# Attention and an int8 product on eight cores: x tiles in four loads, and the first int8 slots in two column blocks

## The chip, the cores and the metric

The kernel runs on all eight cores of one Trainium2 chip. Each core handles one of the eight sequences and no core talks to another. The metric is the device time of the slowest core, in microseconds (us). Before the change three runs took 3337.03, 3343.1 and 3344.38 us, median 3343.1. The engines are called TensorE (PE in the rows, its weight loads PEld), the vector engine (DVE), the scalar engine (ACT), POOL and SP. SP and POOL issue the transfers: SP all plain ones of the ramp and the attention and all transposing ones, POOL all that change the type (float32 or int8 to bf16) and those of the first int8 slots.

## The reference

```python
xn = _layernorm(x, axis=-1)                       # x: 8 sequences of 2048 x 4096, float32
q = (xn @ Wq.T + bq)                              # 32 heads of 128
k = (xn @ Wk.T + bk); v = (xn @ Wv.T + bv)        # 16 heads each, two query heads on one
scores = einsum(q, k) * 1/sqrt(32), causal; w = softmax(scores); attn = einsum(w, v)
# the int8 product, with the same xn
x_scales = max(abs(xn), axis=-1) / 127.0
x_int8 = clip(round(xn / x_scales), -128, 127)
y = einsum('mk,nk->mn', x_int8, w_int8)           # 2048 x 4096 x 4096 in each sequence
y = (y * matmul_out_scale[0]).astype(float16)
out = x + attn + y * weight_scale * x_scales(float16)
```

## The kernel before

A core holds the whole normalised x as bf16 in `xT`, 16 tiles of 128 rows, each transposed so that the contraction lies on the partitions. TensorE's work is an order written out by hand, and all other engines follow it by semaphores.

**The ramp.** For each of 16 tiles SP loads 128 x 4096 float32 of x (2 MB, `load_x`, L302) into one of three buffers; the load of tile tt waits for the normalisation of the tile that had the buffer before. The vector engine takes the statistics (`stats`, L731), the scalar engine and POOL normalise half each (L662, L434), TensorE transposes (`transpose_x`, L515) and the scalar engine copies back (`evac_x`, L653). Tile 0 alone comes in four loads of 512 KB (L374). Between transposes TensorE computes 48 pieces (`piece`, L619), each 32 matmuls of 128 columns for one of the three projections k, v and q of the first heads and one tile. The order of pieces is `PLAN` (L52): the first pieces, after tile 2's transposes, need all of weight block 0; block 1 is needed after tile 4, block 2 after tile 6. POOL issues a weight block in eight loads (`load_w`, L415; 256 KB of float32 that land as 128 KB of bf16): block 0 once x tile 0 is there, then four loads after its half of each normalisation.

**Slots.** From slot 12 on the order is in slots G, each with two halves (L638). A slot has 32 wide matmuls (or 128 narrow ones for v) of a projection, and between them the values of one attention item and the scores of another: 512 items, two a slot, to slot 267. An item's probabilities leave the scalar engine as bf16, SP transposes them with a transposing DMA (`transpose_p`, L352; `pt_big` up to 2048 columns, `pt_sm` up to 1024) and TensorE waits for that transpose before the values (L609). SP also stores each item's result to `s_at` in HBM. In slots up to about 241 x is read again, quantised, transposed by DMA and stored to `s_xqT` in HBM.

**The int8 product.** Slots 256 to 383 are f = 0 to 127: 8 column blocks nb of 512, and in each 16 row tiles tt (nb = f // 16, tt = f % 16). Its x operand is loaded from `s_xqT` into `xT` over the bf16 x (`load_xq`, L425: a tile is four loads of 256 KB). Even blocks have their weights in `W`, odd blocks in `W2`, which shares its place with `qT0`, the x buffers, `kT1`, `v1`, `qT1` and the probabilities and so is free only after attention. Block 0 of the int8 weights comes in 16 sub-loads (`load_sub`, L420; 256 KB landed), the last four, sub-block 1, only when slot 255 is done, since its place in `W` is in use until then (L478). The other blocks come in one load of 4 MB (L505, L509). For every f two strips of 256 KB, of x and of `s_at`, are loaded (`load_strips`, L270) and one is stored (`store_out`, L292), on POOL's queue for f below 12 and on SP's behind all its attention work for the rest. The vector engine finishes an f in four operations (`add_ffn`, L834); TensorE may start f + 2 only when the first of them, y, is done (L534).

**Order of transfers around the change.** POOL's loads are placed by `half_slot(G, half)` (L430), a wait for the scores of that half slot. Before the change: sub-block 0 in slots 252 and 253; xq tiles 0 to 3 in slots 253 to 255, 16 loads in six halves; sub-block 1 after slot 255; xq tiles 4 to 15 one a slot in slots 256 to 267; then block 1 into `W2`, and block 2 into `W` when slot 271 is done.

Of the kernel before, what the change touches and what calls it, by code (L numbers as in the profile page):

```python
# [66 lines left out]

def pj_at(G):

    return max(G - RAMP_SLOTS + 1, 0) + N_PIECES  # L70

# [24 lines left out]
def build_nc():  # L96
# [14 lines left out]
    with ExitStack() as es:  # L111
# [79 lines left out]
        sub1_ld = [semaphore(f"sub1_ld{i}") for i in range(4)]  # L191
# [78 lines left out]
        def load_strips(eng, f):  # L270
            nb, tt = f // NT, f % NT
            if f == 0:
                eng.wait_ge(pv_done, 480)
                eng.wait_ge(pj_free, pj_at(FFN0 - 5))
            ld = early_ld[f % 2] if f < F_EARLY else st_ld[f % 2]
            if 2 <= f < F_EARLY:
                eng.wait_ge(early_st[f % 2], 16 * (f // 2))
            elif f >= F_EARLY:
                eng.wait_ge(out_st[f % 2], 16 * ((f - F_EARLY) // 2 + 1))
            if tt == 0:  # L280
                g_last = 4 * (nb % 4) + 3
                n_last = 32 * g_last + 16 * (nb // 4) + 15
                for j in range(4):
                    eng.wait_ge(at_sto[j], at_ready(n_last))
            eng.dma_start(out=xst[f % 2][:],
                          in_=x[tt * 128:(tt + 1) * 128, nb * 512:(nb + 1) * 512]
                          ).then_inc(ld, 16)
            eng.dma_start(out=ast[f % 2][:],
                          in_=s_at[tt * 128:(tt + 1) * 128, nb * 512:(nb + 1) * 512]
                          ).then_inc(ld, 16)  # L290

        def store_out(eng, f):  # L292
            nb, tt = f // NT, f % NT
# [7 lines left out]
        def _(sp):  # L301
            def load_x(tt):  # L302
                if x_before(tt) >= 0:
                    sp.wait_ge(norm_done, x_before(tt) + 1)
                    if x_before(tt) >= 1:
                        sp.wait_ge(half_done, x_before(tt))
                sp.dma_start(out=x_in(tt),
                             in_=x[tt * 128:(tt + 1) * 128, :]).then_inc(x_ld[X_BUF[tt]], 16)
# [59 lines left out]
            def load_ws(nb):  # L368
                if nb >= 2:
                    sp.wait_ge(r_done, 16 * (nb - 1))  # L370
# [29 lines left out]
            for f in range(F_EARLY, NB * NT):  # L400
                store_out(sp, f - 2)
                if f % NT == 0 and f // NT + 1 < NB and f // NT >= 1:
                    load_ws(f // NT + 1)
# [9 lines left out]
        def _(gp):  # L413
# [6 lines left out]
            def load_sub(j, i, sem):  # L420
                src = wf[0].rearrange("p (j k m) -> p j k m", j=4, k=NK)
                gp.dma_start(out=W[:, j, 8 * i:8 * i + 8, :],
# [31 lines left out]
            for b in range(6, 64):  # L454
# [6 lines left out]
                for j in range(8):  # L461
# [3 lines left out]
                    if b >= 62 and j % 2 == 0:  # L465
                        load_sub(b - 60, j // 2, w_ld[b - 60])
            gp.wait_ge(pj_done, pj_at(slot_of(15, 2, 3)))
            for i in range(4):
                half_slot(FFN0 - 4 + i // 2, i % 2)
                load_sub(0, i, w_ld[0])  # L470
            for i in range(16):
                gp.wait_ge(pj_done, pj_at(slot_of(15, 3, 0)))
                hs = 3 * i // 8
                half_slot(FFN0 - 3 + hs // 2, hs % 2)
                load_xq(i // 4, i % 4)
                if i == 15:
                    load_strips(gp, 0)
            gp.wait_ge(pj_done, pj_at(FFN0 - 1))  # L478
            for i in range(4):
                load_sub(1, i, sub1_ld[i])  # L480
            for tt in range(4, NT):
                G = FFN0 - 4 + tt
                f = G - FFN0
                gp.wait_ge(pj_done, pj_at(slot_of(15, 3, tt // 4)))
                half_slot(G, 0)
                load_xq(tt, 0)
                load_xq(tt, 1)
                if 2 <= f < F_EARLY:
                    load_strips(gp, f)
                half_slot(G, 1)  # L490
                load_xq(tt, 2)
                load_xq(tt, 3)
                if f == 0:
                    load_strips(gp, 1)
                if 1 <= f < F_EARLY - 1:
                    store_out(gp, f - 1)
# [4 lines left out]
            for nb in range(1, NB):  # L501
                if nb % 2 == 1:
                    if nb >= 3:
                        gp.wait_ge(pj_done, pj_at(FFN0 + NT * (nb - 1) - 1))
                    gp.dma_start(out=W2[:].rearrange("p j k m -> p (j k m)"),  # L505
                                 in_=wf[nb]).then_inc(w2_ld, 16)
                else:
                    gp.wait_ge(pj_done, pj_at(FFN0 + NT * (nb - 1) - 1))
# [5 lines left out]
        def _(pe):  # L514
# [15 lines left out]
            def begin_slot(G):  # L530
# [9 lines left out]
                else:  # L540
                    f = G - FFN0
                    nb, tt = f // NT, f % NT
                    if nb == 0:
                        pe.wait_ge(xq_ld[tt], 64)
                    if tt == 0:
                        if nb == 0:
                            pe.wait_ge(w_ld[0], 128 * 31 + 64)
                            pe.wait_ge(w_ld[2], 128 + 64)
                            pe.wait_ge(w_ld[3], 128 + 64)
                        elif nb % 2 == 0:  # L550
                            pe.wait_ge(w_ld[0], 128 * 31 + 64 + 16 * (nb // 2))
                        else:
                            pe.wait_ge(w2_ld, 16 * (nb // 2 + 1))

            def quarter(G, qd):
# [11 lines left out]
                else:  # L567
                    nb, tt = (G - FFN0) // NT, (G - FFN0) % NT
                    wb = W if nb % 2 == 0 else W2
                    if nb == 0 and tt == 0:  # L570
                        pe.wait_ge(sub1_ld[qd], 16)
                    for k in range(8 * qd, 8 * qd + 8):
                        ins = pe.matmul(ps[:], xT[:, tt, k, :], wb[:, :, k, :],  # L573
                                        start=(k == 0), stop=(k == NK - 1))
# [155 lines left out]
        def _(v):  # L730
            def stats(tt):  # L731
                xt = x_in(tt)
                if tt >= 1:
                    v.wait_ge(x_ld[X_BUF[tt]], 16 * (x_turn(tt) + 1))
# [99 lines left out]
            def add_ffn(f):  # L834
                nb, tt = f // NT, f % NT
# [10 lines left out]
                if tt == 0:  # L846
# [93 lines left out]
```

## Time and profile before

| | |
|---|---|
| median of three runs | 3343.1 us |
| profiled execution: its time, its span | 3335.66 us, 3333.9 us |
| spans of the eight cores | 3313.6 to 3333.9 us |
| mean granted TensorE clock, lowest and highest core | 0.987, 0.992 |
| TensorE, vector, scalar, POOL busy | 96%, 56%, 26%, 11% |
| slices of TensorE in tenths (40 slices of 83 us) | 3, then 9 in all but slices 30 to 32, which have 8 |
| granted clock by slices | 7 in the first, 9 in all others |
| one x tile of 2048 KB, one of 512 KB: issue to landing | 10.5 us, 8.2 us |
| one DMA issue on POOL (`load_w`), on SP (`load_x`) | 0.53 us, 0.33 us |

The profile is one execution on the slowest core. The slices show where an engine has gaps; the waits by stretch show who was waited for; the chain follows the last instruction back through whatever released it. A busy share of the DMA engines over 1 means that packets overlap.

### The profile page before, as it was taken

What the parts mean: (1) busy time and instruction counts of PE and PEld (TensorE: products, weight loads), DVE (VectorE), ACT (ScalarE), POOL (GpSimd) and SP (SyncE); (2) the same over time, 40 slices, a digit from 0 to 9 for tenths busy, and PEclk for the clock granted to TensorE, in tenths of its full rate; (3) what the DMA queues carried; (4) which work ended last, traced back from release to release, by engine and by line L of the source; (5) the groups of instructions that cost most, each with busy time, mean ns of one, the idle gap of its engine ahead of it and who ended that gap; (6) DMA issues with size and microseconds to landing.
All of it is one profiled execution on the core that took longest, in us unless ns stands there. A gap on an engine that the chain in (4) does not pass through costs nothing.

```text
span 3333.9 us, 71020 instructions; the slowest of 8 cores (3313.6 to 3333.9 us)
## 1 busy us (share of the span) xinstructions
PE 3210.1 (96%) x25344; PEld 1896.1 (57%) x25344; DVE 1870.0 (56%) x3560; ACT 874.6 (26%) x1702; POOL 366.0 (11%) x653
## 2 busy tenths in 40 slices
PE   3999999999999999999999999999888999999999
PEld 2967567565665657567565665657343444444444
DVE  4746656656656656656656656655463444344444
ACT  4633233333333333233333233233220000000000
POOL 2211111111111111111111111111230000000000
PEclk7999999999999999999999999999999999999999
DMA  9658998988997988887998987988997354434433
GB/s 232 225 98 122 152 147 125 159 140 128 155 142 128 158 143 127 155 142 130 157 144 126 155 145 124 159 132 135 196 225 221 123 173 167 161 123 165 170 115 108
DMA packets 892693, 502.85 MB, mean 151 GB/s; under 512 B 677184, under 2 KB 810304, under 8 KB 889536
## 3 DMA queue, kind: packets, MB, share of 16 engines
q1 hardware_dynamic: 807472, 371.92, 52.6%
q0 software_dynamic: 84880, 126.39, 23.6%
q8 instruction: 213, 3.49, 0.5%
q14 instruction: 128, 1.05, 0.1%
HBM read 305.16 MB, written 83.89 MB: 117 GB/s over the span
## 4 chain that ended last, share of the span: by engine, by line
PE 86%; DMA 6%; DVE 3%; SPq 2%; issue 2%; ACT 0%; POOL 0%; DVEq 0%; ACTq 0%; POOLq 0%
PE pj_ps L565 35%; PE pj_ps L573 24%; PE pj_ps L561 10%; PE s_ps L596 7%; PE o_ps L614 7%; DMA pt_big<-p_big 3%; DVE ngm L813 2%; DMA W<-wqkv 1%; PE pj_ps L628 1%; PE tr_ps L526 1%; SPq L362 1%; PE e_ps L628 1%; DMA ast<-s_at 1%; SPq L323 1%; PE o_ps L628 1%
## 5 line engine op out<-in xcount | busy, mean ns | idle before, releaser
L565 PE MATMUL pj_ps<-xT,W 128*128 128x512 bf16 x5888 | 1330.8, 379 | 0.0
L565 PEld LDWEIGHTS pj_ps<-xT,W 128*128 128x128 bf16 x5888 | 572.2, 98 | 661.0
L573 PE MATMUL pj_ps<-W,xT 128*128 128x512 bf16 x4096 | 898.4, 382 | 15.0 <-DVE y L840 9.0
L813 DVE TENSOR_REDUCE ngm<-s_ps 128x1 f32<-128x128 f32 (+15 forms) x512 | 661.3, 1292 | 54.1 <-DVE s_ps L811 2.0
L573 PEld LDWEIGHTS pj_ps<-W,xT 128*128 128x128 bf16 x4096 | 402.6, 98 | 504.0 <-issue 30.0
L416 POOL DMA_DIRECT2D W<-wqkv x512 | 270.8, 533 | 1906.2 <-PE s_ps L596 1382.8
L703 ACT ACTIVATE p_big<-s_ps,ngm 128x1024 bf16<-128x1024 f32 (+7 forms) x256 | 189.5, 740 | 1035.4 <-DVE ngm L813 1000.3
L561 PE MATMUL pj_ps<-W,xT 128*128 128x128 bf16 x7680 | 448.3, 219 | 0.0
L561 PEld LDWEIGHTS pj_ps<-W,xT 128*128 128x128 bf16 x7680 | 437.5, 98 | 12.9
L596 PE MATMUL s_ps<-kT,qT 128*128 128x512 bf16 (+3 forms) x1280 | 320.1, 348 | 12.3 <-ACT p_big L703 11.2
L697 ACT ACTIVATE p_sm<-s_ps,ngm 128x128 bf16<-128x128 f32 (+7 forms) x256 | 189.5, 740 | 491.3 <-DVE ngm L813 451.6
L820 DVE TENSOR_TENSOR rst<-rsum 128x1 f32<-128x1 f32 x256 | 40.9, 160 | 448.4 <-PE o_ps L614 448.4
L708 ACT ACTIVATE p_big<-s_ps,ngm 128x1024 bf16<-128x1024 f32 x256 | 282.9, 1105 | 22.3 <-DMA pt_big<-p_big 21.8
L840 DVE TENSOR_SCALAR y<-pj_ps,mos_sb 128x512 f16<-128x512 f32 x128 | 95.9, 749 | 339.5 <-PE pj_ps L573 339.4
L614 PE MATMUL o_ps<-v,pt_big 128*128 128x128 bf16 x3200 | 224.1, 220 | 28.7 <-DMA pt_big<-p_big 28.4
L614 PEld LDWEIGHTS o_ps<-v,pt_big 128*128 128x128 bf16 x3200 | 198.6, 98 | 78.2 <-issue 32.4
L830 DVE SCALAR_TENSOR_TENSOR at_st<-o_ps,rcp,bvt 128x128 f32<-128x128 f32 x512 | 179.6, 351 | 92.2 <-DVE rcp L824 46.2
L824 DVE RECIPROCAL rcp<-rsum 128x1 f32<-128x1 f32 x256 | 41.9, 164 | 244.8 <-PE o_ps L614 242.5
L811 DVE TENSOR_TENSOR s_ps<-s_ps,cmask 128x128 f32<-128x128 f32 x512 | 150.0, 293 | 19.4 <-PE s_ps L596 13.4
L845 DVE TENSOR_TENSOR xst<-xst,ast 128x512 f32<-128x512 f32 x128 | 87.6, 684 | 120.1 <-DMA ast<-s_at 119.9
L596 PEld LDWEIGHTS s_ps<-kT,qT 128*128 128x128 bf16 x1280 | 109.0, 98 | 67.0 <-issue 20.1
L614 PEld LDWEIGHTS o_ps<-v,pt_sm 128*128 128x128 bf16 x1152 | 82.5, 98 | 46.1 <-issue 2.3
(74 smaller groups left out, 1487.9 us busy)
## 6 DMA issues: line engine op xcount, KB each, us to landing
W<-wqkv POOLq DMA_DIRECT2D x512, 128.0 KB, 4.1
s_at<-at_st SPq DMA_DIRECT2D x512, 64.0 KB, 3.4
Wf<-x SPq DMA_DIRECT2D x128, 256.0 KB, 3.9
out<-xst SPq DMA_DIRECT2D x118, 256.0 KB, 2.2
xst<-x SPq DMA_DIRECT2D x116, 256.0 KB, 2.9
ast<-s_at SPq DMA_DIRECT2D x116, 256.0 KB, 3.3
W<-wf POOLq DMA_DIRECT2D x7, 4096.0 KB, 14.2
x_t<-x SPq DMA_DIRECT2D x10, 2048.0 KB, 10.5
```

Source lines behind the costliest of these rows:

```text
L416: gp.dma_start(out=W[:, w_slot(b), 4 * j:4 * j + 4, :], in_=wqkv[b][:, j * 512:(j + 1) * 512].rearrange("p (k m) -> p k m", k=4)).then_inc ...
L561: ins = pe.matmul(ps[:, qd * 128:(qd + 1) * 128], xT[:, 4 * tc + qd, k, :], W[:, w_slot(4 * g + kind), k, :], start=(k == 0), stop=(k == N ...
L565: ins = pe.matmul(ps[:], W[:, w_slot(4 * g + kind), k, :], xT[:, 4 * tc:4 * tc + 4, k, :], start=(k == 0), stop=(k == NK - 1))
L573: ins = pe.matmul(ps[:], xT[:, tt, k, :], wb[:, :, k, :], start=(k == 0), stop=(k == NK - 1))
L596: ins = pe.matmul(s_ps[:, base + c0:base + c0 + cw], qT[head][:, qt * 128:(qt + 1) * 128], kT[g % 2][:, c0:c0 + cw], start=True, stop=True)
L614: ins = pe.matmul(o_ps[:, 0:128], src[:, j * 128:(j + 1) * 128], vv[g % 2][:, j, :], start=(j == order[0]), stop=(j == order[-1]))
L697: act.activation(p_sm[:, 0:nl], s_ps[:, 1024:1024 + nl], AF.Exp, bias=ngm[:, n % 4:n % 4 + 1], accum_out=rsum[:, n % 4, 1:2]).then_inc(exB ...
L703: act.activation(p_big[:, 1024:nl], s_ps[:, 1024:nl], AF.Exp, bias=ngm[:, n % 4:n % 4 + 1], accum_out=rsum[:, n % 4, 1:2]).then_inc(exB_do ...
L708: act.activation(p_big[:, 0:1024], s_ps[:, 0:1024], AF.Exp, bias=ngm[:, n % 4:n % 4 + 1], accum_out=rsum[:, n % 4, 0:1]).then_inc(exA_done, 1)
L811: v.tensor_tensor(dg, dg, cmask[:], ALU.add).then_inc(mk_done, 1)
L813: v.reduce_max(ngm[:, n % 4:n % 4 + 1], s_ps[:, base:base + nl], AXX, negate=True).then_inc(mx_done, 1)
L830: v.scalar_tensor_tensor(at_st[n % 4][:], o_ps[:, 0:128], rcp[:, n % 2:n % 2 + 1], bvt[g % 2][:], ALU.mult, ALU.add).then_inc(o_done, 1)
```

## The change

Three things. Each x tile after the first is loaded in four loads of 1024 columns. The first 32 int8 slots are reordered: f = 0 to 15 do tiles 0 to 7, in turn two tiles of block 0 and the same two of block 1; f = 16 to 23 do block 0 with tiles 12 to 15 and 8 to 11, f = 24 to 31 block 1 with the same. Until slot f = 15 block 1's weights (`W1`) lie in the place of x tiles 8 to 11 in `xT`; afterwards they are loaded again into `W2`, in 16 pieces between the loads of the late x tiles. Slot 256 works through its four column sub-blocks one after the other, the late one last. Loads of 256 KB by slot are then: 252 and 253 two each for sub-block 0; 253 and 254 four each for xq tiles 0 and 1; 255 eight for `W1`; 256 four for sub-block 1 and eight for `W1`; 257 and 258 four each; 259 to 266 two each; 267 four.

```diff
@@ -68,6 +68,25 @@
+LATE = [12, 13, 14, 15, 8, 9, 10, 11]
+def ffn_slot(f):
+    if f < 16:
+        return (f // 2) % 2, 2 * (f // 4) + f % 2
+    if f < 32:
+        return f // 8 - 2, LATE[f % 8]
+    return f // NT, f % NT
+def first_of_block(f):
+    return f in (0, 2) or f >= 32 and f % NT == 0
@@ -188,7 +207,8 @@
         w2_ld = semaphore("w2_ld")
-        sub1_ld = [semaphore(f"sub1_ld{i}") for i in range(4)]
+        sub1_ld = semaphore("sub1_ld")
+        w1_ld = semaphore("w1_ld")
         bn_done = semaphore("bn")
@@ -268,7 +288,7 @@
         def load_strips(eng, f):
-            nb, tt = f // NT, f % NT
+            nb, tt = ffn_slot(f)
             if f == 0:
@@ -277,7 +297,7 @@
                 eng.wait_ge(out_st[f % 2], 16 * ((f - F_EARLY) // 2 + 1))
-            if tt == 0:
+            if first_of_block(f):
                 g_last = 4 * (nb % 4) + 3
@@ -290,7 +310,7 @@
         def store_out(eng, f):
-            nb, tt = f // NT, f % NT
+            nb, tt = ffn_slot(f)
             st = early_st[f % 2] if f < F_EARLY - 2 else out_st[f % 2]
@@ -304,8 +324,10 @@
                         sp.wait_ge(half_done, x_before(tt))
-                sp.dma_start(out=x_in(tt),
-                             in_=x[tt * 128:(tt + 1) * 128, :]).then_inc(x_ld[X_BUF[tt]], 16)
+                for j in range(4):
+                    sp.dma_start(out=x_in(tt)[:, j * 1024:(j + 1) * 1024],
+                                 in_=x[tt * 128:(tt + 1) * 128, j * 1024:(j + 1) * 1024]
+                                 ).then_inc(x_ld[X_BUF[tt]], 16)
@@ -367,7 +389,7 @@
                 if nb >= 2:
-                    sp.wait_ge(r_done, 16 * (nb - 1))
+                    sp.wait_ge(r_done, 24 if nb == 2 else 16 * (nb - 1))
                 sp.dma_start(out=ws_row[nb % 2][:],
@@ -399,7 +421,7 @@
                 store_out(sp, f - 2)
-                if f % NT == 0 and f // NT + 1 < NB and f // NT >= 1:
+                if f % NT == NT - 6 and f // NT >= 1 and f // NT + 1 < NB:
                     load_ws(f // NT + 1)
@@ -417,9 +439,9 @@
-            def load_sub(j, i, sem):
-                src = wf[0].rearrange("p (j k m) -> p j k m", j=4, k=NK)
-                gp.dma_start(out=W[:, j, 8 * i:8 * i + 8, :],
+            def load_sub(buf, nb, j, i, sem):
+                src = wf[nb].rearrange("p (j k m) -> p j k m", j=4, k=NK)
+                gp.dma_start(out=buf[:, j, 8 * i:8 * i + 8, :],
                              in_=src[:, j, 8 * i:8 * i + 8, :]).then_inc(sem, 16)
@@ -463,49 +485,67 @@
                     if b >= 62 and j % 2 == 0:
-                        load_sub(b - 60, j // 2, w_ld[b - 60])
+                        load_sub(W, 0, b - 60, j // 2, w_ld[b - 60])
+            W1 = xT[:, 8:12, :, :]
             gp.wait_ge(pj_done, pj_at(slot_of(15, 2, 3)))
...
                 half_slot(FFN0 - 4 + i // 2, i % 2)
-                load_sub(0, i, w_ld[0])
-            for i in range(16):
-                gp.wait_ge(pj_done, pj_at(slot_of(15, 3, 0)))
-                hs = 3 * i // 8
-                half_slot(FFN0 - 3 + hs // 2, hs % 2)
+                load_sub(W, 0, 0, i, w_ld[0])
+            gp.wait_ge(pj_done, pj_at(slot_of(15, 3, 0)))
+            for i in range(8):
+                half_slot(FFN0 - 3 + i // 4, i // 2 % 2)
                 load_xq(i // 4, i % 4)
-                if i == 15:
-                    load_strips(gp, 0)
-            gp.wait_ge(pj_done, pj_at(FFN0 - 1))
+            gp.wait_ge(pj_done, pj_at(slot_of(15, 3, 2)))
+            for j in range(2):
+                half_slot(FFN0 - 1, j)
+                for i in range(4):
+                    load_sub(W1, 1, j, i, w1_ld)
+            load_strips(gp, 0)
+            gp.wait_ge(pj_done, pj_at(slot_of(15, 3, 3)))
             for i in range(4):
-                load_sub(1, i, sub1_ld[i])
-            for tt in range(4, NT):
-                G = FFN0 - 4 + tt
-                f = G - FFN0
-                gp.wait_ge(pj_done, pj_at(slot_of(15, 3, tt // 4)))
-                half_slot(G, 0)
-                load_xq(tt, 0)
-                load_xq(tt, 1)
-                if 2 <= f < F_EARLY:
-                    load_strips(gp, f)
-                half_slot(G, 1)
-                load_xq(tt, 2)
-                load_xq(tt, 3)
-                if f == 0:
-                    load_strips(gp, 1)
-                if 1 <= f < F_EARLY - 1:
-                    store_out(gp, f - 1)
+                load_sub(W, 0, 1, i, sub1_ld)
+            for j in range(2, 4):
+                half_slot(FFN0, j - 2)
+                for i in range(4):
+                    load_sub(W1, 1, j, i, w1_ld)
+            load_strips(gp, 1)
+            for f in range(1, F_EARLY):
+                for half in range(2):
+                    half_slot(FFN0 + f, half)
+                    if f <= 2:
+                        load_xq(f + 1, 2 * half)
+                        load_xq(f + 1, 2 * half + 1)
+                    elif f <= 10:
+                        load_xq(4 + (f - 3) // 2, (f - 3) % 2 * 2 + half)
+                    else:
+                        load_xq(12, 2 * half)
+                        load_xq(12, 2 * half + 1)
+                    if half == 0 and f >= 2:
+                        load_strips(gp, f)
+                    if half == 1 and f < F_EARLY - 1:
+                        store_out(gp, f - 1)
             gp.wait_ge(pv_done, N_ITEMS)
...
                 gp.wait_ge(at_sto[j], at_ready(N_ITEMS - 1))
-            for nb in range(1, NB):
+            for t in range(13, 16):
+                gp.wait_ge(pj_done, pj_at(FFN0 + t - 2))
+                for i in range(4):
+                    load_xq(t, i)
+                    load_sub(W2, 1, t - 13, i, w2_ld)
+            for t in range(8, 12):
+                gp.wait_ge(pj_done, pj_at(FFN0 + t + 7))
+                for i in range(4):
+                    load_xq(t, i)
+                    if t == 8:
+                        load_sub(W2, 1, 3, i, w2_ld)
+            for nb in range(2, NB):
                 if nb % 2 == 1:
-                    if nb >= 3:
-                        gp.wait_ge(pj_done, pj_at(FFN0 + NT * (nb - 1) - 1))
+                    gp.wait_ge(pj_done, pj_at(FFN0 + NT * (nb - 1) - 1))
                     gp.dma_start(out=W2[:].rearrange("p j k m -> p (j k m)"),
...
                 else:
-                    gp.wait_ge(pj_done, pj_at(FFN0 + NT * (nb - 1) - 1))
+                    gp.wait_ge(pj_done, pj_at(FFN0 + (NT * (nb - 1) if nb > 2 else 24) - 1))
                     gp.dma_start(out=W[:].rearrange("p j k m -> p (j k m)"),
@@ -539,18 +579,18 @@
                     f = G - FFN0
-                    nb, tt = f // NT, f % NT
-                    if nb == 0:
+                    nb, tt = ffn_slot(f)
+                    if f < 32:
                         pe.wait_ge(xq_ld[tt], 64)
-                    if tt == 0:
-                        if nb == 0:
-                            pe.wait_ge(w_ld[0], 128 * 31 + 64)
-                            pe.wait_ge(w_ld[2], 128 + 64)
-                            pe.wait_ge(w_ld[3], 128 + 64)
-                        elif nb % 2 == 0:
+                    if f == 2:
+                        pe.wait_ge(w1_ld, 256)
+                    elif f == 24:
+                        pe.wait_ge(w2_ld, 256)
+                    elif f >= 32 and tt == 0:
+                        if nb % 2 == 0:
                             pe.wait_ge(w_ld[0], 128 * 31 + 64 + 16 * (nb // 2))
                         else:
-                            pe.wait_ge(w2_ld, 16 * (nb // 2 + 1))
+                            pe.wait_ge(w2_ld, 256 + 16 * (nb // 2))
@@ -565,13 +605,23 @@
                 else:
-                    nb, tt = (G - FFN0) // NT, (G - FFN0) % NT
-                    wb = W if nb % 2 == 0 else W2
-                    if nb == 0 and tt == 0:
-                        pe.wait_ge(sub1_ld[qd], 16)
-                    for k in range(8 * qd, 8 * qd + 8):
-                        ins = pe.matmul(ps[:], xT[:, tt, k, :], wb[:, :, k, :],
-                                        start=(k == 0), stop=(k == NK - 1))
+                    nb, tt = ffn_slot(G - FFN0)
+                    wb = W if nb % 2 == 0 else (W2 if G - FFN0 >= 24 else xT[:, 8:12, :, :])
+                    if G == FFN0:
+                        j = (2, 3, 0, 1)[qd]
+                        if j == 1:
+                            pe.wait_ge(sub1_ld, 64)
+                        elif j == 0:
+                            pe.wait_ge(w_ld[0], 128 * 31 + 64)
+                        else:
+                            pe.wait_ge(w_ld[j], 128 + 64)
+                        for k in range(NK):
+                            ins = pe.matmul(ps[:, j * 128:(j + 1) * 128], xT[:, tt, k, :], W[:, j, k, :],
+                                            start=(k == 0), stop=(k == NK - 1))
+                    else:
+                        for k in range(8 * qd, 8 * qd + 8):
+                            ins = pe.matmul(ps[:], xT[:, tt, k, :], wb[:, :, k, :],
+                                            start=(k == 0), stop=(k == NK - 1))
                 if qd == 3:
@@ -731,7 +781,7 @@
                 if tt >= 1:
-                    v.wait_ge(x_ld[X_BUF[tt]], 16 * (x_turn(tt) + 1))
+                    v.wait_ge(x_ld[X_BUF[tt]], 64 * (x_turn(tt) + 1))
                 for j in range(8):
@@ -832,7 +882,7 @@
             def add_ffn(f):
-                nb, tt = f // NT, f % NT
+                nb, tt = ffn_slot(f)
                 xs_, as_ = xst[f % 2], ast[f % 2]
@@ -843,7 +893,7 @@
                 v.tensor_tensor(xs_[:], xs_[:], as_[:], ALU.add).then_inc(xa_done, 1)
-                if tt == 0:
+                if first_of_block(f):
                     v.wait_ge(ws_ld[nb % 2], 16 * (nb // 2 + 1))
```

## Rows read from the trace of the kernel before

**Rows 1.** Window: length, busy of five engines, PEclk, DMA share, GB/s
```profile
2700.00:2800.00 100.00, 100.00 (x465) 45.30 (x463) 39.47 (x57) 0.00 (x0) 0.53 (x1) 1.00 0.44 153
```

**Rows 2.** Waits of TensorE, 0 to 230 us: total, times, longest
```profile
PE pj_ps L628 <- DMA W<-wqkv: 20.1, 1, 20.1
```

**Rows 3.** Chain that ended last, 0 to 240 us: start, us, what
```profile
2.45 9.35 DMA x_t<-x
...
16.21 49.05 DMA W<-wqkv
...
84.57 3.57 PE pj_ps L628 x64
```

**Rows 4.** Timeline of the ramp: start, us, engine, line, operation
```profile
30.25 4.84 DVE L738 BATCH_NORM_STATS2 bn<-x_t 128x6 f32<-128x512 f32 x8 [2.59 <-DMA x_t<-x]
...
41.84 3.57 PE L526 MATMUL tr_ps<-ident,xT 128*128 128x128 bf16 x32 [5.39 <-ACT xT L666]
...
87.98 1.95 PE L526 MATMUL tr_ps<-ident,xT 128*128 128x128 bf16 x32
...
97.24 1.95 PE L526 MATMUL tr_ps<-ident,xT 128*128 128x128 bf16 x32
...
187.67 0.22 PE L596 MATMUL s_ps<-kT,qT 128*128 128x128 bf16 x1 [0.93 <-DVE qT L802]
```

**Rows 5.** Windows of place B, the sum over 2338 to 2580
```profile
2417.00:2515.00 98.00, 80.55 (x475) 40.94 (x473) 58.09 (x112) 24.63 (x54) 31.69 (x60) 0.94 1.11 218
...
sum 242.00, PE 199.72 PEld 96.62 DVE 117.13 ACT 43.91 POOL 56.43; mean PE 39.94 PEld 19.32 DVE 23.43 ACT 8.78 POOL 11.29
```

**Rows 6.** Waits of TensorE, 2290 to 2600 us
```profile
PE o_ps L614 <- DMA pt_big<-p_big: 26.1, 9, 6.0
PE pj_ps L573 <- DVE y L840: 9.0, 2, 8.1
PE pj_ps L573 <- DMA W<-wf: 6.1, 1, 6.1
```

**Rows 7.** Chain that ended last, 2280 to 2600 us
```profile
2307.71 3.45 PE pj_ps L565 x16
...
2316.54 3.45 PE pj_ps L565 x16
...
2368.65 6.43 DMA W<-wf
...
2375.22 6.51 PE pj_ps L573 x16
...
2451.65 14.75 DMA pt_big<-p_big
...
2528.04 13.73 DMA ast<-s_at
```

**Rows 8.** DMA queues, 2290 to 2330 us: packets, MB, share of 16 engines
```profile
q1 hardware_dynamic: 12135, 3.28, 47.5%
```

**Rows 9.** DMA queues and issues (median us to landing), 2400 to 2515 us
```profile
q0 software_dynamic: 5271, 17.29, 61.3%
q1 hardware_dynamic: 25273, 6.79, 48.2%
...
xT<-s_xqT POOLq DMA_DIRECT2D x38, 256.0 KB, 6.9
...
ast<-s_at POOLq DMA_DIRECT2D x10, 256.0 KB, 6.2
```

**Rows 10.** DMA queues, 20 to 40 us (q1 is SP's, q0 POOL's)
```profile
q1 hardware_dynamic: 621, 4.89, 74.9%
q0 software_dynamic: 738, 0.67, 24.8%
```

**Rows 11.** DMA queues, 0 to 20 us
```profile
q1 hardware_dynamic: 728, 4.39, 79.4%
```

**Rows 12.** DMA queues, 2575 to 2620 us
```profile
q1 hardware_dynamic: 3643, 6.62, 46.5%
```

## The prediction

> **What bounds the kernel now.** I read the page's slices, then TensorE's waits by stretch, then the chain of waits inside the stretches that have any. TensorE is busy for 96% of the span. From 400 to 2290 us every slice shows it busy nine tenths or more, and in the int8 stage afterwards a window of 100 us is 100 us busy [rows 1]. So only two places can give time back, and the change touches both.
>
> Place A is the ramp, up to the first scores at 187.7 us. TensorE has only transposes to do until 65.5, because the first weight block, issued in eight loads of 128 KB from 12.4 us on, has its last piece down 49 us later [rows 2, 3]. The wait itself is 20.1 us. From there on TensorE is nearly solid.
>
> Place B is 2338 to 2580, where attention ends and the int8 product begins. TensorE is busy 199.7 of 242 us there, so 42.3 are idle [rows 5]. Its waits: 26.1 on transposed probabilities, 9.0 on the vector engine's y, 6.1 on W from wf [rows 6]. The granted clock also falls below 1.00 after such waits: the 16 matmuls behind the wf wait took 6.51 us, others take 3.45 [rows 7]. Five places of this kind cost 3.1, 2.2, 1.5, 2.8 and 1.8, 11 us together. Place B thus loses 53 us, and the cause is transfers. An undisturbed slot (two halves) takes 8.83 us [rows 7]. From 2400 to 2515 the POOL queue fills 61.3% and SP's 48.2% of the DMA engines, and one transpose landed after 14.75 us [rows 7, 9].
>
> **The change, part by part.** The sum is made against the profiled execution, 3335.66 us (span 3333.9 and 1.8 around it). The median shown is 3343.1, 7.4 more.
>
> **A. x tiles in four loads.** An x tile is 128 rows of 16 KB, a W piece 128 rows that land as 1 KB each. From 20 to 40 us SP's queue moved 4.89 MB, some 298 packets of 16 KB at 0.80 us (74.9% of 20 us x 16 engines, over 298), POOL's 0.67 MB, some 656 packets of 1 KB at 0.12 us [rows 10]. That is two W packets to one of x: W advances by packets, not by bytes. Between 4 KB packets it should advance far faster. Their price is not shown cleanly. From below: 2 KB packets in 2575 to 2620 cost 0.104 us (46.5% of 45 x 16 us over some 3234), so 0.21 for 4 KB and 512 x 0.21 / 16 = 6.7 us a tile, against 6.4 now [rows 12]. From above: tile 0, already in four loads, took about 0.28 us a packet (79.4% of the first 20 us x 16 is 254, less some 140 packets of 16 KB at 0.80, over 512), so 8.9 us a tile [rows 11]. I take 6.7: that row is a full stretch, the other is the first traffic of all cores.
>
> W block 0 is 64 packets for each DMA engine. Two of them and one x packet take 0.45 us, so 14 us on the average engine. Now the average engine needs about 36 and the last 49, a factor of 1.4; with it 20 us, so landed at 34 to 38 instead of 65. Then x is what is late. A tile is transposed 11.6 us after its x landed (30.25 to 41.84 for tile 2) [rows 4]. In order of bytes x5 is down at 2.5 + 6 x 6.7 + 16 W pieces x 0.96 (128 x 0.12 / 16) = 58, its transposes at 70; now they start at 87.98. Tile 6 has some of block 2's pieces beside it: 58 + 6.7 + 5 = 70, transposes at 82 against 97.24 [rows 4]. From there TensorE has 160 matmuls of 128 columns a tile, 8.9 us at 3.57 for 64, and 7.15 for the last tiles, which do 128 [rows 3], against 6.7 for x. So the lead of 15 us is kept: **-15**. The bounds are 0 (x is the pace, rival 1) and -19 (the whole wait less one start at the low clock). 45 more issues on SP, 0.33 us each and three to a tile, lie beside 8.9 us a tile on a queue that does nothing else there. Without that cover they would cost 1 us a tile.
>
> The Trainium skill speaks against this part: "DMA: Bandwidth & Descriptors", Rules for kernel authors, wants loads of at least 1 MiB for full bandwidth, and its fit under Anatomy of one DMA puts about 2 us on each. By that fit, an estimate, four loads of 512 KB one behind the other would be 12.8 us where one of 2 MB is 6.8, and the ramp would go by x. Against it stands tile 0: its four loads were all down at 11.8 us, 10.7 after the first issue, where a load of 2048 KB takes 10.5 by the page [rows 3]. Rival 1 is what the rule would give here.
>
> **B1. Entry into the int8 product (slot 256).** Now TensorE waits 6.1 us for sub-block 1, whose loads start when slot 255 ends, plus 3.1 of clock: 9.2 [rows 6, 7]. Afterwards slot 256 works sub-blocks 2, 3, 0, 1 with narrow matmuls, 64 in 3.57 us against 16 wide ones in 3.45 [rows 3, 7]: +0.2. Sub-block 1 is then due 0.9 + 3.6 + 1.0 + 1.8 = 7.3 us into the slot. Its first piece now lands 6.43 us after issue [rows 7]; the fourth is issued 1.6 later, into a fuller queue, so 8 to 10. A residual of 0 to 3, I take 2.2 with clock. Queued behind this wait are the values and scores of the next half, and every slot. **-6.8** (bounds -9 to +1).
>
> **B2. Slots 253 to 258.** Loads of 256 KB on POOL's queue per slot, by the half_slot lists: now 8, 5, 5, 8, 4, 4 = 34; after 6, 4, 8, 12, 4, 4 = 38, the strips unchanged. The other losses here are now 3.8 us before 2368 and 8.2 around 2410 (6.0 wait, 2.2 clock), part of [rows 6]. One load costs 61.3% of 115 us over 67 loads (38+10+10+9) = 1.05 us of all engines [rows 9]. Four more are 4 us in a stretch that is over-full: **+3** (bounds -4 to +15: no long transpose, or one more like the 14.75 us one).
>
> **B3. Slots 259 to 268.** Two xq loads a slot instead of four, since tiles 8 to 15 come after attention. Per slot of now 11.25 us: 7 loads x 1.05 = 7.4 and SP's 5.4, 12.8 in all, at a share of 1.11 or a little over [rows 5, 9]. After: 5 x 1.05 = 5.3 and 4.2 (47.5% of 8.83) to 5.4, so 9.5 to 10.7 [rows 8]. Divided by 1.11 this is 8.6 to 9.6 us a slot against 8.83 undisturbed: 0 to 0.8 a slot, and lumps. The stretch 2417 to 2515 loses 17.5 us (98 less 80.55) and 4.3 of clock [rows 5]; I leave 8: **-13.5** (bounds -20 to -4).
>
> **B4. After attention.** Now strip load 12 takes 13.73 us beside the 4 MB of W2 [rows 7], TensorE waits 9.0 for y, and 1.8 of clock follow. Afterwards W2 comes as 16 pieces mixed with 12 xq loads, POOL issues them at 0.53 us each in the first slots, and W for block 2 only after f = 23. Strips of 2 KB rows then meet 2 KB packets. If load 12 takes 6.2 us, the median of the crowded stretch [rows 9], y(13) is ready when f = 15 wants it: **-9.3** (bounds -10.8 to +3, the latter if strips crawl through the whole burst). xq 12 is due at f = 16, 13 at f = 17, 8 to 11 at f = 20 to 23 with four slots' cover each, W2 at f = 24: no wait there. Without that cover each would be up to a load of 7 to 8 us.
>
> The other edits (one semaphore for four, ws_row six slots ahead, output order) touch stretches that are solid: 0. The ws load moved on SP's queue passes a few stores and strip loads, no compute.
>
> Sum: -15 - 6.8 + 3 - 13.5 - 9.3 = -41.6: 3294 against the profiled run, 3301.5 against the median. I forecast the middle, **3298**.
>
> **Rivals.**
> 1. The ramp gains nothing, because x is the pace. At 8.9 us a tile, 16 tiles and 32 W pieces keep the engines for 2.5 + 142 + 31 = 175 us, tile 15 is transposed at 187 and the ramp ends near 194, 7 later than now; at the price half way it is zero. For it: the first 20 us. Against it: the 2 KB packets. With 0 for the ramp: 3298 + 15 = 3313.
> 2. The transposes stay slow. Small packets compete by number, and the five loads of seven that stay in a slot keep transposes as they are: B3 gives 4 and B2 costs 8: 3298 + 9.5 + 5 = 3313, and 3320 with half a ramp.
> 3. Slower. Place: slots 255 to 258. The 20 loads there in two slots, where 13 stood, hold each of the four or five big transposes at the 14.75 us that is now the longest, about 10 us of wait and 3 of clock each: 5 x 13 = 65 instead of the 3 taken: 3298 + 62 = 3360. It decides from the fourth such transpose. Against it: in the most crowded stretch now one in ten does it.
> 4. No change to speak of: no ramp gain, the transposes as in rival 2, and B4 at its bad end: 3298 + 15 + 14.5 + 9 = 3336.
>
> **How the numbers follow.** Forecast 0.58, rival 1 0.16, rival 2 0.15, rival 3 0.05, rival 4 0.06. The forecast's own spread is the bounds taken together, about 15 us either way; rivals 1 and 2 lie between 3305 and 3325. The range 3278 to 3322 leaves out the best case (ramp -19, B3 -20), the upper part of these two and rivals 3 and 4, 2 in 10. About 0.2% (7 us) is what a measurement of this kernel can tell from no change. Faster by more: 0.87; within: 0.07; slower: 0.06.
>
> **What would show it.** A: the last piece of W block 0 lands before 45 us, the first weight products start near 45 to 50, the first scores near 172. If W is early and the scores are not, rival 1 holds, and the vector engine's waits on x show it. B1: a wait on wf in slot 256 under 3 us. B2 and B3: waits on transposed probabilities of 16 to 20 us in place of 26, most of them before slot 259, and POOL's queue at 45 to 50% from there. B4: no y wait over 2 us and no strip landing over 9. The forecast is wrong if place B still loses over 45 us or the ramp ends after 180.

## The result and the profile after

The changed kernel takes 3330.15 us (median of 22 runs), the kernel before 3345.05 (median of 22) in the same series. The ratio is 0.9954 with a 95% interval of 0.9938 to 0.9970: 15 us faster, where 45 were forecast and 3278 to 3322 was the range. Some executions of any kernel here run with one half of the cores at a lower clock; the medians hold them, every ratio leaves them out, and where a profile below was such a one, only the four cores of its other half are read.

The profiled execution of the changed kernel has a span of 3314.1 us on its slowest core, core 5, against 3333.9 on core 6 before. The execution of the changed kernel took 3315.63 us, the lowest of its 22, so the terms read from it may be better than the usual ones. The cores differ, so the means of all eight stand beside it:

| mean of eight cores, us | before | after |
|---|---|---|
| TensorE waits for W from wqkv in the ramp | 17.0 | 0 |
| first scores (end of the ramp) | 180.7 | 178.7 |
| wait on wf in slot 256 | 4.9 | 3.8 |
| waits on transposed probabilities, big and small, 2270 to 2620 | 24.1 | 10.7 |
| waits on y | 8.4 | 8.6 |
| TensorE busy in 2330 to 2620 | 251.7 | 265.7 |
| granted clock in 2330 to 2620 | 0.94 | 0.97 |

So the transposes gave what they should and more, the ramp gave 2 us for a wait of 17 removed, and the waits on y stayed. One profile is one draw: over all profiles of this case the waits on transposed probabilities are 10.1 to 18.4 with the new slots and 19.8 to 24.1 without them, those on wf 2.2 to 3.8 and 4.5 to 4.9.

**The ramp.** TensorE's waits of core 5 from 0 to 230 us (us in total, times, longest), where [rows 2] had the wait for W:

```profile
PE tr_ps L566 <- ACT xT L716: 35.8, 5, 13.9
PE tr_ps L566 <- ACT xT L722: 16.5, 1, 16.5
```

and on core 6 before, same stretch:

```profile
PE tr_ps L526 <- ACT xT L666: 20.9, 3, 12.5
```

L716 is the normalisation of a tile by the scalar engine, L666 the same before: 35.8 us in 5 waits where 20.9 in 3 stood. The W wait has gone over into it, and behind it stands x. The chain that ended last, same core (start, us, what), has no W in it, where [rows 3] had 49.05 us of W:

```profile
22.78 28.02 DMA x_t<-x
...
63.97 17.31 DMA x_t<-x
```

And the timeline beside [rows 4] (the first line is tile 1, in one of the three x buffers):

```profile
22.82 4.84 DVE L788 BATCH_NORM_STATS2 bn<-xTf 128x6 f32<-128x512 f32 x8 [7.75 <-DMA xTf<-x]
...
49.81 4.09 PE L678 MATMUL pj_ps<-xT,W 128*128 128x128 bf16 x64
50.89 4.85 DVE L788 BATCH_NORM_STATS2 bn<-x_t 128x6 f32<-128x512 f32 x8 [9.55 <-DMA x_t<-x]
...
83.39 1.95 PE L566 MATMUL tr_ps<-ident,xT 128*128 128x128 bf16 x32 [1.04 <-ACT xT L716]
...
93.35 1.95 PE L566 MATMUL tr_ps<-ident,xT 128*128 128x128 bf16 x32
...
183.44 0.22 PE L646 MATMUL s_ps<-kT,qT 128*128 128x128 bf16 x1 [0.93 <-DVE qT L852]
```

The first weight products start at 49.8, as forecast. But tile 3 of x has only landed at 50.9 (39.6 before), and tiles 5 and 6 are transposed at 83.4 and 93.4, not at 70 and 82. The first scores come at 183.4, past the 180 that the prediction gave as a sign of being wrong.

**The end of attention.** TensorE's waits of core 5, 2290 to 2600 us, beside [rows 6]:

```profile
PE o_ps L664 <- DMA pt_big<-p_big: 10.3, 8, 3.1
PE pj_ps L623 <- DVE y L890: 9.7, 3, 5.2
PE pj_ps L619 <- DMA W<-wf: 4.0, 1, 4.0
PE o_ps L664 <- DMA pt_sm<-p_sm: 1.2, 1, 1.2
```

The queues, 2400 to 2480, beside [rows 9]. POOL's share is 60.0% against 61.3%, although a slot has five loads instead of seven: a slot is now also shorter, and a load takes more of the engines (42 loads in these 80 us, 1.14 us each by the sum of B2, against 1.05):

```profile
q0 software_dynamic: 3451, 11.31, 60.0%
q1 hardware_dynamic: 21105, 5.68, 46.3%
```

The timeline after attention shows what y waits for (line 895 adds the strips, line 305 loads them, line 316 stores):

```profile
2505.31 0.39 SPq L316 DMA_DIRECT2D out<-xst  x1
...
2513.97 0.69 DVE L895 TENSOR_TENSOR xst<-xst,ast 128x512 f32<-128x512 f32 x1 [11.94 <-DMA ast<-s_at]
...
2515.22 0.33 SPq L305 DMA_DIRECT2D xst<-x  x1
...
2527.95 0.69 DVE L895 TENSOR_TENSOR xst<-xst,ast 128x512 f32<-128x512 f32 x1 [10.98 <-DMA ast<-s_at]
...
2531.21 9.15 PE L623 MATMUL pj_ps<-W,xT 128*128 128x512 bf16 x32 [5.23 <-DVE y L890]
```

The store of f = 11 takes 9.9 us (2505.3 to the next load's issue at 2515.2) and the strips of f = 13 another 12.7. POOL has issued 24 loads of xq and W2 in a row from 2503.6 to 2516.4. Before, one strip load took 13.7 beside one load of 4 MB [rows 7]. Now two transfers in a row take 10 and 13 beside many small ones.

### The profile page after: what moved, and what is told of

Same layout as the page of the kernel before. It is cut to its first block, busy times and chain, and to the rows that moved or that the text cites. A ratio compares the mean times of both kernels' runs of the same rounds, so it can differ in the third digit from the quotient of the medians.

```text
span 3314.1 us, 71277 instructions; the slowest of 8 cores (3297.8 to 3314.1 us)
## 1 busy us (share of the span) xinstructions
PE 3207.9 (97%) x25440; PEld 1899.4 (57%) x25440; DVE 1868.5 (56%) x3560; ACT 875.8 (26%) x1702; POOL 382.6 (12%) x684
## 4 chain that ended last, share of the span: by engine, by line
PE 85%; DMA 6%; DVE 3%; SPq 2%; issue 2%; ACT 1%; DVEq 0%; ACTq 0%
PE pj_ps L605 36%; PE pj_ps L623 24%; PE pj_ps L601 9%; PE s_ps L646 7%; PE o_ps L664 7%; DMA pt_big<-p_big 3%; DVE ngm L863 2%; DMA x_t<-x 2%; PE pj_ps L678 1%; SPq L384 1%; DMA out<-xst 1%; DVE bn L788 0%; SPq L345 0%; PE e_ps L678 0%; PE o_ps L678 0%
## 5 line engine op out<-in xcount | busy, mean ns | idle before, releaser
L623 PE MATMUL pj_ps<-W,xT 128*128 128x512 bf16 x3808 | 826.4, 380 | 6.6 <-DVE y L890 6.6
L623 PEld LDWEIGHTS pj_ps<-W,xT 128*128 128x128 bf16 x3808 | 372.6, 98 | 456.1 <-issue 10.6
L601 PEld LDWEIGHTS pj_ps<-W,xT 128*128 128x128 bf16 x7680 | 437.5, 98 | 12.9
L646 PE MATMUL s_ps<-kT,qT 128*128 128x512 bf16 (+3 forms) x1280 | 319.3, 347 | 12.9 <-ACT p_big L753 11.4
L664 PE MATMUL o_ps<-v,pt_big 128*128 128x128 bf16 x3200 | 223.1, 219 | 15.9 <-DMA pt_big<-p_big 15.5
L880 DVE SCALAR_TENSOR_TENSOR at_st<-o_ps,rcp,bvt 128x128 f32<-128x128 f32 x512 | 179.5, 351 | 92.3 <-DVE rcp L874 46.3
L861 DVE TENSOR_TENSOR s_ps<-s_ps,cmask 128x128 f32<-128x128 f32 x512 | 149.6, 292 | 19.4 <-PE s_ps L646 13.5
```

The costliest lines, as they stand in the source:

```text
L601: ins = pe.matmul(ps[:, qd * 128:(qd + 1) * 128], xT[:, 4 * tc + qd, k, :], W[:, w_slot(4 * g + kind), k, :], start=(k == 0), stop=(k == N ...
L623: ins = pe.matmul(ps[:], xT[:, tt, k, :], wb[:, :, k, :], start=(k == 0), stop=(k == NK - 1))
L646: ins = pe.matmul(s_ps[:, base + c0:base + c0 + cw], qT[head][:, qt * 128:(qt + 1) * 128], kT[g % 2][:, c0:c0 + cw], start=True, stop=True)
L664: ins = pe.matmul(o_ps[:, 0:128], src[:, j * 128:(j + 1) * 128], vv[g % 2][:, j, :], start=(j == order[0]), stop=(j == order[-1]))
L861: v.tensor_tensor(dg, dg, cmask[:], ALU.add).then_inc(mk_done, 1)
L880: v.scalar_tensor_tensor(at_st[n % 4][:], o_ps[:, 0:128], rcp[:, n % 2:n % 2 + 1], bvt[g % 2][:], ALU.mult, ALU.add).then_inc(o_done, 1)
```

## The experiments

All figures are means over the cores read, ratios are to the kernel before on the same chip.

**1. Each part alone.** x tiles in four loads alone:

```diff
 # kernel before, load_x
-                sp.dma_start(out=x_in(tt), in_=x[tt * 128:(tt + 1) * 128, :])
+                for j in range(4):
+                    sp.dma_start(out=x_in(tt)[:, j * 1024:(j + 1) * 1024], in_=...)
```

> The kernel before with x tiles in four loads and nothing else. Theory (the ramp trades the wait for W for a wait for x, byte for byte): the wait of 20 us for W block 0 is gone, tile 3 and 4 land 8 to 13 us later than before, the first scores come on the mean of the eight cores only 0 to 4 us earlier, ratio to before 0.999 to 1.000. Rival (the small gain of the ramp was this one core's luck and the split is worth the 15 us forecast): first scores 12 us or more earlier on the mean, ratio 0.996.

Measured 0.9985 (0.9958 to 1.0012). The W wait is 0 on all cores, first scores at 178.8 against 180.7, tile 3 landed at 44 to 51 us against 36 to 40.

> The changed kernel with each x tile again in one load. Theory: the whole gain comes from the int8 slots: ratio to before 0.995, the W wait of some 20 us back on the cores that had it, first scores as before within 2 us. Rival (the split carries a part): ratio 0.997 to 0.998, that is 7 to 10 us given back.

The changed kernel with one load a tile: 0.9940 (0.9903 to 0.9976), W wait 17.2 us, first scores at 178.7, the same as with four loads. So the split of x is worth nothing that can be measured, and the slots carry the gain.

**2. x tiles in two loads.**

> The changed kernel with each x tile in two loads of 1 MB, rows of 8 KB. Theory (zero sum between W and x, with slack on the x side up to tile 5): W block 0 down at 45 to 52 us, tile 4 at about 52 instead of 60, first scores 2 to 6 us earlier than with four loads. Rival (the 4 KB rows themselves are slow): tile 4 lands as early as with one load and W late, first scores as with one load.

0.9940 (0.9913 to 0.9967), first scores at 183.0, the latest of all. Both expectations missed. Tile 4 landed at 46 to 51 us and the wait for W block 0 was gone, but the next one came: 14.2 us on the mean for block 1 (`e_ps`, the first piece of v), 16.7 with what followed. The wait moved from block 0 to block 1. Between the three forms first scores differ by 4 us and the whole kernel not beyond its intervals.

**3. The changed kernel again,** on the chip of 1 and 2.

> The changed kernel unaltered, as the yardstick on this chip: ratio to before 0.994 to 0.997, y waits of 8 to 10 us after attention, W wait in slot 256 of 4 us, the waits on transposed probabilities in place B at 10 to 14.

No ratio came out. On cores 4 to 7 of its profile: y 8.6, wf 3.2, transposed probabilities 18.4 (10.9 big, 7.5 small, more than the expected 10 to 14): this term moves by several us from run to run.

**4. Who has the bytes?** Two kernels read weight blocks 0 to 3 from the int8 weights, the changed one and the one before. Loads, packets and landed bytes are as in theirs, the bytes read for W a quarter.

```diff
-                             in_=wqkv[b][:, j * 512:(j + 1) * 512]...
+                             in_=(wf if b < 4 else wqkv)[b][:, j * 512:(j + 1) * 512]...
```

> The changed kernel, with weight blocks 0 to 3 of the ramp read from the int8 weights instead of the float32 ones: the same loads, landed bytes and packets, a quarter of the bytes read (so the first heads' k, v and q are not the reference's). Theory (in the ramp the source bytes of x and W share one rate, some 280 GB/s a core): 3.1 MB less by the time tile 4 is down, so tile 4 lands 8 to 11 us earlier, near 48, and the first scores come 8 us or more earlier, near 168 to 171 on the mean. Rival (packets and the DMA engines' turns are what costs): landings and first scores as in the changed kernel within 2 us.

On cores 4 to 7 the first scores came at 165.5, 14 us earlier than in the changed kernel's same four (179.6), tile 4 was down at 44 to 45 us instead of 55 to 61. The theory holds, by more than it asked, and the rival falls.

> The kernel before (x tiles in one load), with weight blocks 0 to 3 of the ramp read from the int8 weights: same loads, packets and landed bytes, a quarter of the bytes read (first heads' k, v, q not the reference's). Theory (W's lateness behind 16 KB packets is a matter of turns, x's lateness one of source bytes): the wait for W block 0 stays at 12 to 17 us on the mean, though the bytes read for it are a quarter. Rival (bytes alone set both): the wait falls to under 5 us and the first scores come 8 us or more earlier.

The theory of turns fell: the wait for W was 2.5 us on the mean (0 on five of eight cores) instead of 17.0, and the first scores came at 162.3 instead of 180.7, on core 6:

```profile
161.62 0.22 PE L596 MATMUL s_ps<-kT,qT 128*128 128x128 bf16 x1 [0.98 <-DVE qT L802]
```

The queues of core 6 from 20 to 60 us (packets, MB landed, share) in the kernel before:

```profile
q1 hardware_dynamic: 950, 9.76, 72.2%
q0 software_dynamic: 1470, 1.34, 28.1%
```

in the changed kernel:

```profile
q1 hardware_dynamic: 2425, 7.79, 60.4%
q0 software_dynamic: 2471, 2.25, 43.4%
```

and in the kernel before with W from int8:

```profile
q1 hardware_dynamic: 1016, 10.64, 74.6%
q0 software_dynamic: 3350, 3.05, 32.2%
```

A float32 W piece reads twice what it lands, an int8 one half. So the bytes read on this core are 9.76 + 2.68 = 12.4 MB, 7.79 + 4.50 = 12.3, and 10.64 + 1.53 = 12.2, that is 304 to 311 GB/s. Over all eight cores the same sum gives 303 to 320 GB/s before, 296 to 316 in the changed kernel and 270 to 318 with W from int8, on the mean 314, 304 and 300; cores 4 to 7 of the changed kernel with W from int8 read 290. The bytes landed are not so alike: 11.1, 10.0 and 13.7 MB on core 6. What the split gives W (1.8 MB more read) it takes from x (2.0 MB less), and TensorE needs both: tile 5 and blocks 0 and 1.

A W packet also got dearer or cheaper with its source: 28.1% of 40 us x 16 over 1470 is 0.12 us, 32.2% over 3350 is 0.06. And 5.2 of them went by for one x packet of 16 KB, where 2.5 did before (3350 over 649, 1470 over 596). So it is not a fixed number of turns that holds W back; the queues share out a rate of reading that moves by up to 8% between these kernels. The shares of the two queues add up to 100, 104 and 107% of the engines, so whether the engines or the memory set this rate is not shown.

**5. The waits on y.** W2 and late xq loads one slot apart:

> The changed kernel, with the 28 late xq loads and 16 pieces of W2 spread one slot at a time over f = 12 to 21 instead of issued in bursts as soon as allowed. Theory (the y waits of 8.6 us come from the strips of f = 12 to 16 queueing among the burst): y waits under 4 us on the mean, ratio to before 0.002 lower than the changed kernel's, about 0.993. Rival (SP's late start at f = 12 sets them, behind its attention work): y waits stay at 7 to 9 us, ratio as the changed kernel.

0.9949 (0.9914 to 0.9984), y waits 8.2 us. The edit did not do what it says for the first loads. POOL is free only after the last stores of attention, when the slots it was to wait for are over, so 12 xq loads still went out at once, as the timeline of that kernel's core shows:

```profile
2512.02 6.34 POOL L448 DMA_DIRECT2D xT<-s_xqT  x12 [23.45 <-DMA s_at<-at_st]
```

> The changed kernel without the reload of block 1: f = 24 to 31 use block 0's weights again (a wrong column block), and W for block 2 is loaded only after f = 31, which will make a wait of its own at f = 32. Theory: without the 16 pieces the y waits before f = 20 fall to 2 to 4 us. Rival (late start of SP's strips): they stay at 7 to 9 us.

y waits 5.3 us: the W2 pieces are worth 3 of 8.6 (the five eight-core profiles that keep all these loads have 8.2 to 10.5, cores 4 to 7 of experiment 4's first kernel even 13.7), both expectations (2 to 4, 7 to 9) missed from either side. Then the two suspects, singly and together:

```diff
-F_EARLY = 12
+F_EARLY = 14          # strips of f = 12, 13 on POOL's queue, issued once slot f - 1 is done
...
-            for t in range(13, 16): ...   # xq 13 to 15 and 12 of 16 W2 pieces in a row
+            for f, t, k in ((12, 13, 0), (15, 14, 0), (16, 15, 2), (17, 8, 2), (18, 9, 3),
+                            (19, 10, 3), (20, 11, 3), (21, None, 3)):   # after slot f - 1: xq t, k pieces
```

> The changed kernel with only the strips of f = 12 and 13 moved from SP's to POOL's queue. If SP's late start is the larger half, y waits fall from 8.6 to 3 to 4 us on the mean; if the burst of 24 loads is, they stay at 6 or more.

> The changed kernel with only the true pacing: when POOL comes free it issues xq 13 alone; xq 14 after f = 14, the rest one slot apart, W2 from f = 15. If the burst is the larger half, y waits fall to 3 to 4 us on the mean; if SP's late start is, they stay at 6 or more.

> The changed kernel with both mends: strips of f = 12 and 13 on POOL's queue (F_EARLY 14, issued when slot f - 1 is done), and the late xq loads and W2 pieces truly one slot apart (xq 14 only after f = 14, W2 from f = 15 on). Theory (the y waits have two halves, SP's late start and the burst): y waits under 2 us on the mean, ratio to before 0.992, some 7 to 9 us better than the changed kernel. Rival (the wait comes back as one for xq or W2, or the stores of POOL are late): y waits or a new wait of 5 us or more, ratio 0.995.

> As e11_both, but x tiles in one load. Theory (the x split moves the wait from W to x and is worth nothing): ratio equal to e11_both's within 0.1%, first scores within 1.5 us of its. Rival (the split is worth a few us): 0.2% or more slower than e11_both.

Strips early alone: y waits 6.2 us, so less than half. Pacing alone: 11.3 on cores 0 to 3, in up to six pieces, against 9.5 on the same four cores of the changed kernel, so no gain; that pieces spread out disturb more slots of strips while SP is still behind would explain it, but was not tested. Both: 3.9, with x in one load 2.3, short of the under 2 expected. Each single run thus spoke against its own suspect as the larger half; only together do they take more than half away. The ratios of the last two are 0.9950 (0.9918 to 0.9982) and 0.9934 (0.9907 to 0.9961), where 0.992 was expected; they were also to lie within 0.1% of each other, and differ by 0.16%, within their intervals. The 5 us that y lost are thus not seen in the total of the first; its waits on transposed probabilities were 16.4 instead of 10.7 in the profiled run. The second is the lowest ratio of all, but its interval overlaps the changed kernel's, so that it beats it is not shown. The split of x again brings nothing (first scores 178.9 with it, 179.5 without).

**6. Without W1.** The 16 loads of slots 255 and 256 left out, block 0's weights used in their place:

> The changed kernel without the 16 loads of W1: f = 2 to 15 use block 0's weights for block 1 (wrong numbers there). Theory (these loads in slots 255 and 256 are what still delays sub-block 1 and the transposes): the wait on wf in slot 256 falls from 3.8 us on the mean to under 1.5, waits on transposed probabilities from 10.7 to 5 or less. Rival (sub-block 1 is late by its own latency): the wf wait stays at 3 to 4 us.

wf wait 2.3 us instead of 3.8, transposed probabilities 11.3 instead of 10.7. Neither the under 1.5 of the theory nor the 3 to 4 of the rival came, and 2.3 lies within the 2.2 to 3.8 of the profiles that keep these loads, so that they delay sub-block 1 is not shown. For the transposes the theory fails: W1's loads are not what still delays them.

## Why the prediction was wrong, point by point

- **A, -15 forecast, -4.2 on the profiled cores, -2.1 on the mean.** This is the step that failed: the times at which x lands. W block 0 was down before 45 us, as forecast (core 5 issued its eight loads from 12.9 to 17.3, and no W load of the first 60 us took longer than 22.5). The price of a 4 KB packet was right too (60.3% of 20 us x 16 engines over 894 packets is 0.216 us, in the second 20 us after). And from the transposes of tile 6 on the lead was kept: 90.4 us to the first scores before, 90.1 after. But tiles 5 and 6 were down at 71.8 and 81.4 on core 5, on the mean of eight cores at 66.5 and 75.5, where the sum had 58 and 70.
  - Most of this was lost at the start. At 6.7 us a tile from 2.5 us on, tile 1 was due at 15.9; it landed at 22.8, on the mean at 21.2. The 4.39 MB of [rows 11] showed this slow start, and I set that row aside as the first traffic of all cores, though the sum begins with just that traffic.
  - The prices were not the fault. At the measured 0.31 MB read per us a tile is 6.8 us and a W piece 0.85, almost the 6.7 and 0.96 taken, and tile 5 would again be due at 57. Of the rest, 3.2 us on the mean and 6.9 on core 5, up to 3.8 may be four W pieces more than the 16 counted, which POOL issued on core 5 from 59.3 to 61.5, before tile 5 was down; what is left is open.
  - What the runs show in place of the gain is an exchange: x and W together read 12.2 to 12.4 MB in 40 us on core 6 whatever the packets (experiment 4), W's wait of 17.0 us went, the first scores came 2 us earlier. The split cannot raise that rate, and by the eight-core means it cost 3% of it (314 GB/s before, 304 after).
  - The 15 us were also summed on core 6, whose ramp of 187.7 was the longest of the eight; the mean was 180.7.
  - Rival 1 named the outcome (nothing gained, x the pace), with another cause, the dearer packet. Its 0.28 us was not seen: 0.216 in the second 20 us, 0.25 in the first (76.0% of 20 us x 16 over 977 packets of 4 KB).
  - The Trainium skill's rule of at least 1 MiB a load ("DMA: Bandwidth & Descriptors", Rules for kernel authors) asks for such loads where the highest bandwidth is wanted. The traces agree in direction, but those 3% are all that loads of 512 KB lost here. The fit on that page of the Trainium skill (Anatomy of one DMA), about 2 us a load, is stated for loads issued by POOL, and x tiles go on SP's queue; the four of tile 0 had taken 10.7 us where the prediction's estimate by the fit was 12.8.
- **B1, -6.8 forecast.** The term was too large: on core 5 the residual is 4.0 us and some 1.4 of clock, so -3.8. Sub-block 1 came later than the 2.2 taken allowed, within the bounds; that the fuller queue did it is not shown (experiment 6). The new order of sub-blocks did hide three quarters of the slot.
- **B2, +3.** Core 5 has 8.4 us of waits on transposes up to slot 258 and 3.4 of clock, against 12.0 before: 0. No long transpose came; rival 3 is out.
- **B3, -13.5.** Right in mechanism and too small: from slot 259 on the waits are 3.1 us, at a granted clock of 1.00 (2409 to 2515), against 17.5 and 4.3 of clock: -18.7. These 5 us more than forecast hide part of the misses.
- **B4, -9.3.** The second step that failed. 9.7 us of waits and 4.1 of clock against 10.8: +3, the bound that I had set "if strips crawl". They crawled: 9.9 us for a store and 12.7 for a load, not 6.2. I took the price of a strip from the stretch in which POOL issues three or four loads a slot with pauses, and applied it to 24 in a row. And I left SP's late start as it was: its first strips come only behind its last stores of attention.
- The stretch from 230 to 2290 has 14.6 us of waits against 12.7, +1.9, which nothing in the change explains. Together: -4.2 - 3.8 + 0 - 18.7 + 3 + 1.9 = -21.8, and the spans differ by 19.8.

The forecast's median rested on the middle between a profiled run and three runs; the longer series moved the median of before by 2 us only, so this is no part of the error. The sign was right, but of the 45 us forecast 15 came, and they came from the slots.

## What to carry to other kernels

Before removing a wait for one transfer, add up the bytes read by all transfers that the same work needs, and divide by the rate that the stretch already shows, its start included. If the sum is as long as the stretch, expect a new order or packet size to move the wait, as here, and little else. A price per transfer holds only for the number in flight beside it: a stretch with pauses does not price a burst. When transfers are moved out of one crowded stretch, look at who is just late in the one that gets them.

## What the runs showed of the hardware

In the ramp, from 20 to 60 us and with all eight cores loading, a core read 314 GB/s on the mean with 16 KB packets of x, 304 with 4 KB packets, and 300 with 16 KB packets and W from int8 (single cores 270 to 320). Two more kernels with one load a tile gave 317 and 319, the split alone 306, two loads a tile 310. Loads that change type from float32 to bf16 cost 0.11 to 0.12 us a landed kilobyte packet, from int8 0.06. In the ramp of the changed kernel one core of each neighbouring pair (1, 2, 4 and 6) had tile 3 at 44 to 47 us and the other (0, 3, 5 and 7) at 50 to 51; with the split alone it was again one of each pair (1, 2, 5, 6 at 44 to 47). It is not always so: in the first kernel of experiment 5 cores 0 and 1 both had it at 49 to 50. That the pair shares a rate was not tested.
